# Value products and head outputs of the last stage in twos

## The diff under test

Value products no longer alternate with head outputs one by one. After three products the head outputs of tiles 0 and 1 follow, then two products and two tiles of head outputs each time, and at the end one product and the last two tiles. Every wait on a semaphore stays in its function; the wait for the value weights is made once. VectorE's order of work and the other engines' is as it was.

```diff
             def heads(n):
 
-                for t in range(NT + 1):
-                    if t < NT:
-                        k = weight_ready("fv")
-                        if t < 4:
-                            pe.wait_ge(sem["y_ev"], n + t - 3)
-                        else:
-                            pe.wait_ge(sem["v_ev"], t - 3)
-                        out = bank[t % 4][:]
-                        ts = slice(t * P, (t + 1) * P)
-                        three_passes(out, lambda c: xt_hi[:, c, ts], lambda c: xt_lo[:, c, ts],
-                                     lambda c: w_hi[:, k, c, :], lambda c: w_lo[:, k, c, :]).then_inc(sem["n_mm"], 1)
-                    if t >= 1:
+                k = weight_ready("fv")
+                for t in range(NT):
+                    if t < 4:
+                        pe.wait_ge(sem["y_ev"], n + t - 3)
+                    else:
+                        pe.wait_ge(sem["v_ev"], t - 3)
+                    out = bank[t % 4][:]
+                    ts = slice(t * P, (t + 1) * P)
+                    three_passes(out, lambda c: xt_hi[:, c, ts], lambda c: xt_lo[:, c, ts],
+                                 lambda c: w_hi[:, k, c, :], lambda c: w_lo[:, k, c, :]).then_inc(sem["n_mm"], 1)
+                    if t % 2 == 0 and t >= 2:
+                        head_outputs(t - 2)
                         head_outputs(t - 1)
+                head_outputs(NT - 2)
+                head_outputs(NT - 1)
```

## What the kernel has to compute

```python
qkv = (x @ W_qkv + b_qkv).reshape(B, S, 3, H, hd)      # x: (32, 32, 512), H = 16, hd = 32
q, k, v = (qkv[:, :, 0], qkv[:, :, 1], qkv[:, :, 2])
attn = jnp.einsum('bqhd,bkhd->bhqk', q, k) / jnp.sqrt(jnp.asarray(hd, x.dtype))
attn = jax.nn.softmax(attn, axis=-1)
attn_out = jnp.einsum('bhqk,bkhd->bqhd', attn, v).reshape(B, S, D)
...
return attn_out + moe_out
```

## The kernel as it stood

| what | before |
|---|---|
| median of 3 runs | 439.44 us (438.65 to 441.22) |
| the profiled execution: time, span | 440.67 us, 438.9 us |
| granted TensorE clock, mean share of full speed | 0.992 |
| busy PE, PEld (weight load) | 421.7 us (96%), 338.7 us (77%) |
| busy DVE, ACT, POOL | 238.2, 156.1, 199.8 us |
| matmuls in the program | 5284, each with a weight load |

### One profiled run, no edit

How to read it: one execution, slowest core, us unless ns; L and a number is a source line. 1 busy time by engine, 2 the same in 40 slices (tenths; PEclk the granted TensorE clock), 3 DMA queues, 4 the chain that set the end, 5 groups by cost and what they waited for, 6 DMA issues and landing times.

```text
span 438.9 us, 12183 instructions
## 1 busy us (share of the span) xinstructions
PE 421.7 (96%) x5284; PEld 338.7 (77%) x5284; DVE 238.2 (54%) x466; ACT 156.1 (36%) x228; POOL 199.8 (46%) x193
## 2 busy tenths in 40 slices
PE   6999999999999999999999999999999999899893
PEld 3887888878888787888877887878878888777672
DVE  2783744635546578514346257265154665768376
ACT  4452252433333333415013311323765556630000
POOL 3656047554530336366004343001998777635710
PEclk8999999999999999999999999999999999999998
DMA  8932005020000002041101301104566778744753
GB/s 275 399 150 96 1 1 196 3 97 3 3 3 1 3 4 97 4 157 41 58 0 73 119 1 60 38 1 161 186 253 240 264 240 267 236 145 125 199 169 123
DMA packets 15884, 49.36 MB, mean 112 GB/s; under 512 B 2480, under 2 KB 2896, under 8 KB 13136
## 3 DMA queue, kind: packets, MB, share of 16 engines
q1 hardware_dynamic: 12368, 38.02, 24.1%
q0 software_dynamic: 2880, 9.44, 7.3%
q10 hardware_dynamic: 576, 1.05, 0.7%
HBM read 39.06 MB, written 9.44 MB: 111 GB/s over the span
## 4 chain that ended last, share of the span: by engine, by line
PE 79%; DMA 6%; DVE 5%; issue 4%; POOL 4%; SPq 1%; ACT 1%; ACTq 0%; POOLq 0%; DVEq 0%
PE bank L415 20%; PE bank L417 19%; PE bank L416 19%; DMA b_exp<-b_experts_dram 6%; PE bank L506 4%; POOL w_lo L1147 3%; PE bank L532 3%; PE bank L461 2%; PE bank L592 2%; PE bank L515 2%; PE bank L570 2%; PE bank L474 1%; PE bank L477 1%; PE bank L471 1%; PE bank L550 1%
## 5 line engine op out<-in xcount | busy, mean ns | idle before, releaser
L1147 POOL TENSOR_TENSOR w_lo<-w_stage,w_hi 128x512 fp32r<-128x512 f32 x48 | 62.0, 1322 | 18.1 <-ACT w_hi L871 18.1
L415 PE MATMUL bank<-xt_hi,w_hi 128*128 128x512 f32 x160 | 66.7, 417 | 1.0 <-issue 1.0
L417 PE MATMUL bank<-xt_hi,w_lo 128*128 128x512 f32 x160 | 62.7, 392 | 0.0
L416 PE MATMUL bank<-xt_lo,w_hi 128*128 128x512 f32 x160 | 62.4, 390 | 0.0
L1175 POOL TENSOR_TENSOR p_rows<-p_rows,row_inv 128x512 f32<-128x512 f32 x16 | 16.7, 1045 | 74.0 <-DVE row_inv L1428 74.0
L899 ACT ACTIVATE q_t<-bank,bias_col 128x512 f32<-128x512 f32 x24 | 16.5, 688 | 73.1 <-PE bank L417 73.1
L1275 POOL DMA_INDIRECT g_rows<-xn_rows_dram,row_token x20 | 20.6, 1032 | 40.7 <-DVE row_token L1709 31.8
L415 PE MATMUL bank<-w_hi,xt_hi 128*128 128x512 f32 x96 | 39.0, 406 | 0.0
L416 PE MATMUL bank<-w_lo,xt_hi 128*128 128x512 f32 x96 | 37.5, 390 | 0.0
L417 PE MATMUL bank<-w_hi,xt_lo 128*128 128x512 f32 x96 | 37.5, 390 | 0.0
L415 PEld LDWEIGHTS bank<-xt_hi,w_hi 128*128 128x128 f32 x160 | 30.1, 188 | 8.4 <-issue 2.9
(11 more groups left out here) (193 smaller groups left out, 904.9 us busy)
## 6 DMA issues: line engine op xcount, KB each, us to landing
w_stage<-weights_dram SPq DMA_DIRECT2D x9, 1024.0 KB, 5.3
y_rows_dram<-y_rows SPq DMA_DIRECT2D x20, 256.0 KB, 3.7
w_stage<-w_experts_dram SPq DMA_DIRECT2D x4, 1024.0 KB, 5.4
e_stage<-w_experts_dram SPq DMA_DIRECT2D x4, 1024.0 KB, 5.8
c_stage<-ctx_tail_dram SPq DMA_DIRECT2D x3, 1024.0 KB, 5.4
x<-x_in_dram SPq DMA_DIRECT2D x2, 1024.0 KB, 13.1
xn_rows_dram<-xn SPq DMA_DIRECT2D x8, 256.0 KB, 2.0
b_exp<-b_experts_dram SPq DMA_DIRECT2D x8, 256.0 KB, 5.2
```

Source lines behind the costliest of these rows:

```text
L415: pe.matmul(out, l_hi(c), r_hi(c), start=(c == 0), stop=False)
L416: pe.matmul(out, l_hi(c), r_lo(c), start=False, stop=False)
L417: mm = pe.matmul(out, l_lo(c), r_hi(c), start=False, stop=(c == KC - 1))
L1147: ins = pool.tensor_tensor(w_lo[:, k, c, :], stage[:, c, :], w_hi[:, k, c, :].bitcast(F32), ALU.subtract)
```

## On the chip

Change in run time: +0.92%.

The changed kernel took 445.7 us (median of 7 runs, 441.13 to 448.35) against 439.44 us (438.08 to 442.54) of the kernel before. The ratio, which leaves out one disturbed run (448.35 us), is 1.0092, with a 95% interval of 1.0062 to 1.0123: about 4 us slower, 2.7 to 5.4. The medians of all runs lie further apart, 6.3 us.

What follows compares the result with a forecast made beforehand. The prediction took TensorE's way to the eighth value product, with 6.56 us of VectorE behind it, as the bound: 5.6 us new pauses less 1.8 us old pauses and 0.6 us switches, net 3.2 us; 442.8 us, range 440.0 to 445.5.

Steps and rivals of the forecast that it cites:

- The reading it rested on: TensorE, last stage: pauses 127 and then 381 matmuls apart, read as instruction blocks fetched one ahead; a second block lacks time.
- The path: Last 45 us: the end moves with the eighth value product; VectorE works 6.56 us unbroken from the last bias add.
- Size of the pauses: TensorE head blocks: three new pairs pause 1.87 us each, 5.6 us, against 1.8 us of single-block pauses.
- a pair may lose 3.7 us while the gathers run: Head pairs during the gathers: places 127 matmuls apart were 5.0 us apart, so 3.7 us may be lost instead of 1.87.
- Switches: TensorE, between products and head outputs: three switches into small matmuls and back removed, 0.2 us each, 0.6 us saved.
- The other side: Last stage: pairs pause no more than singles, seventh bias add stops delaying VectorE; about 2 us faster, 437.4 us; faster 0.08.

## Review

### Why the prediction was right, and what it left out

**Main cause, shown.** The pairs make TensorE run out of instructions. Two head tiles in a row are 256 small matmuls, counted in records of the trace; new instructions arrive in blocks of some 127, and a pair runs through them faster than they arrive: in three of the four pairs the next block was not there when TensorE needed it. In the changed kernel the three pairs ahead of the eighth value product took 14.72 us, the same six tiles alone 10.85 us. All its listed idle time on TensorE in this stage, 7.8 us in three pauses, is such waiting, none of it for another engine. Each pause ended 1.2 to 1.6 us after a 16 KB packet of the instruction queue was through. With 64 extra matmuls put in front, the pauses stood exactly 64 matmuls earlier in their pairs. With half of the heads left out, so that a pair needs one block, no pair ahead of the eighth product paused, and pairs and singles took 433.39 and 433.34 us.

The page "Runtime: NRT & Kernel Launch" of the Trainium skill, section "Instruction fetch mechanics", says that each engine's instructions are refilled in blocks of 16 KiB, 256 instructions, the next one while the present one runs. The trace agrees: some 127 matmuls with their weight loads are some 255 instructions, and the packets of the queue hold 16 KB each. The page also says that this is hidden because instructions are dispatched more slowly than they are fetched. For these small matmuls the measurement decides otherwise, with pauses of 2.06 to 2.94 us.

**The reading it rested on.** The prediction read the pauses of the kernel before as standing at multiples of 127 matmuls: 127 between two of them, 381 to the next. The second count is 509, as a head block was left out. It is four times 127, so the rule that was drawn from it stands.

**The path.** The prediction took the end to follow the eighth value product, with 6.56 us of unbroken VectorE work behind it. After the change it was 6.55 us. This step held.

**Size of the pauses.** It gave every pair a pause of 1.87 us, three as new, took 1.8 us of pauses in single blocks as gone, and had net 3.8 us. The six head tiles took 3.87 us longer by their starts. That the net came out is luck, for two errors of some 1.9 us cancel. Against 1.21 us for an undisturbed block the pairs lost 1.0, 4.3 and 2.2 us, in sum 7.5; the singles of before had lost 3.6 us, not 1.8, because delays too short to be listed as pauses count too. And not every pair paused: the second for 2.94 us, the third for 2.06 us, the first not at all, since the place at which TensorE had to wait for a block fell into the long products behind it, where it cost 0.2 us. With 64 extra matmuls in front, that place lay inside the first pair, which paused for 2.09 us. Its remark that a pair may lose 3.7 us while the gathers run compares with 1.0 and 4.3 us for the first two pairs.

**Switches.** Three switches from products into head outputs and back were put at 0.6 us saved. At full clock the products took some 0.7 us less, of which the hesitation took back 0.2. So this was right, and it doesn't weigh against one pause.

**What was left out: the clock.** In the 2.94 us pause of the second pair the granted clock fell to 0.50 (1.2 GHz) and stayed there for some 4 us of the products behind it, and two products took 7.86 us instead of 5.66: 2.2 us that no term of the sum held. The profiled stage so became 5.6 us longer, not 3.2. Of the runs that the ratio is made of, those with a mean clock of 0.994 took 441.13 and 443.17 us, those at 0.979 to 0.988 took 444.11 to 445.95 us; the low end is about what the pauses alone predict, 439.44 + 3.2 = 442.6 us. So the forecast of slower was right for its reason. That the measured 4 us lie above its 3.2 us by a part of the clock's cost fits these runs but was not isolated. On 439.44 us the ratio gives 443.5 us, inside the forecast 440.0 to 445.5; the median of all seven runs, 445.7 us, lies just above it.

**The other side.** The prediction's way to a faster kernel was that pairs pause no more than singles; VectorE would then get the seventh product's bias add earlier, worth 2 us. With half of the heads left out that case is real: no pauses ahead of the eighth product, and still no gain from pairs, 433.39 against 433.34 us. But there VectorE held the end in both orders (TensorE waited 1.04 and 0.61 us for its last bias add), so this doesn't show what the earlier add would be worth with whole heads.

### What to carry to other kernels

Dense runs of very small matmuls use up instructions faster than they arrive: here runs of 128 paused for at most 1.35 us, mostly not at all, while most runs of 256 paused for 1.7 to 2.9 us. Whether one does depends on where the blocks of instructions begin in it, so a few instructions more ahead of it can bring a pause or take it away. Long matmuls between the small ones aren't only work, they give the next instructions time to come, so alternate the two where the order is free. A pause marked issue whose distance to the next is a fixed number of instructions points to this. A packet of the instruction queue shortly before its end speaks for it, and moving it by adding instructions ahead of it is a cheap proof.

### What was not expected of the hardware

- A pause of 2 to 3 us on TensorE can cost about as much again through the clock. With the head outputs of tiles 4 and 5 alone made a pair, there were 2.40 us of pause and then a product at 0.50 of the clock, 5.42 us instead of 2.95.
- It doesn't follow from the length of the pause alone. The clock fell with pauses of 2.94 and 2.40 us, and with 64 extra matmuls put in front also with those of 2.09, 1.91 and 2.00 us (means of 0.59, 0.77 and 0.58 in the 4 us stretches from 406, 422 and 430 us). In the changed kernel it stayed at 1.00 around one of 2.06 us and through the last pair with one of 2.78 us. What decides it stays open.
- The gathers' traffic doesn't make the pauses, and whether it lengthens them is open. In the changed kernel it looks so: 2.94 us at a DMA share of 0.71, 2.06 us at 0.17 behind the gathers. With the 64 extra matmuls it doesn't: 2.09 and 1.91 us at shares of 0.71 and 0.62, 2.00 us behind the gathers.
